# Recommendation tower on one core: an eighth feature by one-hot products, the second layer three tiles behind, dense features placed a tile ahead

## The chip, the cores and the metric

One core of a Trainium2 chip runs the whole kernel. The metric is device time in microseconds (us), the median of several runs. TensorE's clock is granted at one of two levels, 1.2 or 2.4 GHz, and the profile gives the mean as a share of the higher one.

## The reference

For each of 2048 samples, 26 embedding rows of 128 numbers are looked up (tables of 1,000 to 125,000 rows); together with the sample's dense features they make 27 vectors. The network's input holds the dense features, all 351 dot products of pairs of these vectors, and the dense features again; three layers follow.

```python
B, F, D = (2048, 26, 128)
sd = jnp.einsum('bfd,bd->bf', sparse_values, dense_features)
ss = jnp.einsum('bfd,bgd->bfg', sparse_values, sparse_values)
iu, ju = jnp.triu_indices(F, k=1)
z = jnp.concatenate([dense_features, sd, ss[:, iu, ju]], axis=1)
...
h = jnp.concatenate([z, r_dense_features], axis=1)
h = jnp.maximum(h @ W_top1 + b_top1, 0.0)    # 607 -> 512
h = jnp.maximum(h @ W_top2 + b_top2, 0.0)    # 512 -> 256
y = h @ W_top3                               # 256 -> 1
```

All is float32.

## The kernel before

The 2048 samples are 16 tiles of 128, and the tiles are taken in eight pairs: an even tile (u = 0) and an odd one (u = 1). The features are numbered 1 to 26; number f is the table `tbl_{f-1}`. There are two ways to get a feature's vectors, transposed to [128 numbers, 128 samples]:

- **Cold** (19 features, `COLD_GROUPS`, five groups): GpSimd issues an indirect DMA (L323) for each feature and tile, which gathers 128 rows into `rows[u]`; TensorE transposes each (L594) into a PSUM bank `tp`; ScalarE copies a group (`empty_cold`, L496) from there into `feats[u]`.
- **Hot** (7 features with at most 1,250 rows, `HOT_PAIRS`, four groups, the last with one feature): the whole table stays in SBUF, as chunks of K = 125 rows, 8 or 10 chunks each, split into a rounded part and a rest (`split_step`, `parts`). VectorE makes a one-hot matrix for a group and both tiles of a pair (`make_onehot`, L362, one compare a chunk at L381, of 516 columns for two features and 264 for one), and TensorE multiplies it with the chunks (`onehot_products`, L583: two matmuls a chunk and feature, 256 columns). ScalarE copies the result for both tiles (`empty_hot`, L502).

There are two one-hot buffers, so group i + 2 is made once the products of group i are done, and two `tp` banks, which the entries of `BATCHES` take in turn: hot 0, cold 0, hot 1, cold 1, hot 2, cold 2, hot 3, cold 3, cold 4 of the even tile, then cold 0 to 4 of the odd one. The next pair's first two one-hots are made between the even tile's gram copies and the odd one's (`next_ids_and_tiles`, L433).

Each tile then has its **gram**: four halves (HALVES) of eight float32 matmuls, each of which the trace shows as two instructions (L613), into two PSUM buffers in turn. VectorE and ScalarE each copy their part of a half into `dots` (`copy_grams`); half h waits until half h - 2 has been copied. SyncE then issues the DMAs that pack the pairs from `dots` into `z`, the input of the first layer.

The **first layer** of tile t - 2 goes in four chunks between the transposes of tile t (`LAYER1_AFTER`, L109), its Relu on ScalarE (`relu1`, L510) before the gram copies. The **second layer** of tile t - 2 (`layer2`, L639) stands between the first and the second half of tile t's gram, the **third** (`layer3`) after the third half; VectorE's part (`relu2`, L396) stands after its copies of the first half. `place_dense` (L517) puts the dense features of a tile into `feats[u]` on ScalarE, ahead of that tile's copies.

Each engine works through its own instructions in order. `over_pairs` (L218) writes pair 0 out, then the loop over pairs 1 to 6, then pair 7; between pair 0 and the loop TensorE waits for the weights, and VectorE adds the two halves of the dense weights (L461). SyncE loads each hot table into memory that is not needed yet (`staged`, L236), and a load of the weights that uses the same memory waits until the table has been split. `there(t)` is true for a tile that exists, and for every tile in the loop.

## Time and profile before

| | |
|---|---|
| median of 3 runs | 418.91 us (417.99 to 419.11) |
| profiled execution | 419.3 us, span 417.5 us |
| TensorE matmul | busy 365.6 us, 88% |
| TensorE weight load | busy 354.6 us, 85% |
| GpSimd | busy 294.9 us, 71% |
| VectorE | busy 266.7 us, 64% |
| ScalarE | busy 208.5 us, 50% |
| mean granted clock of TensorE | 0.975 |
| chain that ended last | TensorE 58%, VectorE 19%, GpSimd 9%, issue 8%, ScalarE 3% |

The span is that of the instructions; the execution's time is 1.8 us more. The page abbreviates the engines: PE is TensorE's matmuls, PEld its weight loads, DVE VectorE, ACT ScalarE, POOL GpSimd. A shown matmul lasts longer than it keeps the next one waiting, so the starts of neighbouring rows tell what work takes. In rows with a bracket, the bracket is the time that the engine sat idle ahead of the row and what ended it.

### The profile page before, as it was taken

Reading aid. Unit: us, or ns where it says so; the run is one execution under the profiler, and the core shown is the slowest. Engines: PE = TensorE matmul, PEld = TensorE weight load, DVE = VectorE, ACT = ScalarE, POOL = GpSimd, SP = SyncE. Lnnn points to the kernel's source line nnn. Section 1 sums busy time; section 2 is a strip of 40 time slices with the busy share of each in tenths; the row PEclk is TensorE's granted clock in tenths of the full one; section 3 lists DMA queues with packets and bytes.
Section 4 is the critical chain, followed back from the end, with each engine's and each line's share of the span. In section 5 each row is a group of like instructions: output and inputs, shape, how many; then the busy total and the mean of one; then the engine's idle time right before and its main releaser. Section 6 shows DMA issues by size and latency. Waiting matters only on the chain.

```text
span 417.5 us, 8249 instructions
## 1 busy us (share of the span) xinstructions
PE 365.6 (88%) x3058; PEld 354.6 (85%) x3058; DVE 266.7 (64%) x497; ACT 208.5 (50%) x386; POOL 294.9 (71%) x314
## 2 busy tenths in 40 slices
PE   0658837999999998999999998999999998999797
PEld 0657737999889998999889988999889988989696
DVE  5984546935968289735967289735967289725063
ACT  2254645255743584455643583455643583455540
POOL 5877777777777777777777777777777777777110
PEclk9969968899999999999999999999999999999999
DMA  7996122242223322241223322242223322221100
GB/s 201 278 311 206 52 72 58 68 143 55 70 60 68 138 65 60 68 146 51 69 61 82 122 68 58 68 147 51 69 64 99 103 69 57 70 57 52 39 14 7
DMA packets 21248, 37.51 MB, mean 90 GB/s; under 512 B 7465, under 2 KB 13575, under 8 KB 21234
## 3 DMA queue, kind: packets, MB, share of 16 engines
q0 software_dynamic: 9824, 19.97, 17.9%
q1 hardware_dynamic: 11236, 17.29, 13.6%
q8 instruction: 9, 0.15, 0.2%
q10 hardware_dynamic: 174, 0.07, 0.1%
q14 instruction: 5, 0.04, 0.0%
HBM read 34.21 MB, written 0.01 MB: 82 GB/s over the span
## 4 chain that ended last, share of the span: by engine, by line
PE 58%; DVE 19%; POOL 9%; issue 8%; ACT 3%; DMA 1%; DVEq 0%; POOLq 0%
PE tp L583 24%; PE gp L613 19%; DVE onehot L381 14%; POOL rows L323 9%; PE h1p L625 5%; PE h2p L635 4%; DVE dots L345 3%; PE tp L594 3%; ACT feats L494 3%; PE h1p L623 2%; DMA rows<-in_tbl,idx 1%; DVE h L400 1%; PE gp L716 1%; DVE h2w L404 0%; DMA ids_all<-in_ids 0%
## 5 line engine op out<-in xcount | busy, mean ns | idle before, releaser
L323 POOL DMA_INDIRECT rows<-in_tbl,idx x304 | 292.4, 962 | 94.5 <-issue 90.9
L381 DVE TENSOR_SCALAR onehot<-hot_ids,row_of 125x516 fp32r<-125x516 int32 (+1 forms) x272 | 159.3, 659 | 17.8 <-PE tp L583 15.7
L494 ACT ACTIVATE feats<-tp 128x256 f32<-128x256 f32 (+2 forms) x176 | 103.2, 728 | 91.5 <-PE tp L583 80.4
L583 PE MATMUL tp<-onehot,table_part 125*128 125x256 f32 x928 | 123.6, 293 | 22.9 <-DVE table_part L430 19.2
L583 PEld LDWEIGHTS tp<-onehot,table_part 125*128 125x128 f32 x928 | 117.4, 198 | 24.4 <-issue 23.7
L613 PE MATMUL gp<-feats 128*123 128x104 f32 x1024 | 122.1, 275 | 15.9 <-ACT feats L494 9.1
L613 PEld LDWEIGHTS gp<-feats 128*123 128x123 f32 x1024 | 116.0, 191 | 20.3 <-issue 13.3
L494 ACT ACTIVATE dots<-gp 27x208 f32<-27x208 f32 x128 | 76.4, 597 | 85.5 <-PE gp L613 84.7
L345 DVE COPY dots<-gp 27x208 f32<-27x208 f32 x128 | 74.1, 579 | 68.5 <-PE gp L613 67.1
L594 PE MATMUL tp<-ident,rows 128*128 128x128 f32 x304 | 47.0, 277 | 9.0 <-ACT feats L494 4.3
L625 PE MATMUL h1p<-z,w1z 126*128 126x128 f32 x360 | 50.0, 274 | 0.0
L594 PEld LDWEIGHTS tp<-ident,rows 128*128 128x128 f32 x304 | 34.5, 142 | 13.6 <-issue 5.7
L625 PEld LDWEIGHTS h1p<-z,w1z 126*128 126x128 f32 x360 | 45.0, 191 | 0.0
L360 DVE COPY idx<-ids_all 128x26 int32 (+1 forms) x16 | 3.3, 205 | 49.2 <-PE tp L594 46.7
L635 PE MATMUL h2p<-h,w 128*128 128x128 f32 x248 | 30.8, 277 | 1.6 <-ACT h L514 1.2
L635 PEld LDWEIGHTS h2p<-h,w 128*128 128x128 f32 x248 | 29.0, 192 | 1.8 <-ACT h L514 1.4
L623 PE MATMUL h1p<-dense,w1d 128*128 (+1 forms) x120 | 23.2, 275 | 0.0
L623 PEld LDWEIGHTS h1p<-dense,w1d 128*128 128x128 f32 x120 | 18.1, 191 | 0.0
L514 ACT ACTIVATE h<-h1p,vectors 128x128 f32<-128x128 f32 x56 | 15.8, 370 | 0.8 <-PE h1p L625 0.7
L400 DVE TENSOR_SCALAR h<-h2p,vectors 128x128 f32<-128x128 f32 x30 | 9.2, 347 | 7.0 <-PE h2p L635 6.8
L259 POOL DMA_DIRECT2D z<-dots x3 | 1.8, 611 | 16.3 <-ACT dots L494 16.3
L494 ACT ACTIVATE feats<-dense 128x128 f32 (+1 forms) x16 | 7.2, 452 | 0.2
(38 smaller groups left out, 53.9 us busy)
## 6 DMA issues: line engine op xcount, KB each, us to landing
hot_ids<-in_hot_ids SPq DMA_DIRECT2D x7, 912.0 KB
rows<-in_tbl,idx POOLq DMA_INDIRECT x304, 2.5
rows<-in_tbl SPq DMA_DIRECT2D x2, 448.0 KB
dots<-in_tbl SPq DMA_DIRECT2D x2, 448.0 KB
w1z<-in_W_pairs SPq DMA_DIRECT2D x1, 768.0 KB, 9.5
hot_ids<-in_hot_ids SPq DMA_DIRECT2D x1, 652.5 KB
dense<-in_dense_by_tile SPq DMA_DIRECT2D x1, 640.0 KB, 4.0
z<-dots SPq DMA_DIRECT2D x16, 39.0 KB
```

The lines of the kernel that those rows point to most:

```text
L323: pool.indirect_dma_start(rows[u][:, row_at[f] * D:(row_at[f] + 1) * D], None, io[f"tbl_{f - 1}"][:, :], bass.IndirectOffsetOnAxis(idx[u][ ...
L345: last = copy(dst[:, h * HALF:(h + 1) * HALF, :, j], src[j * PAD:j * PAD + NF, :, j * (NF - 1):(j + 1) * (NF - 1)])
L381: made = dve.tensor_scalar(to, found, row_of32[0:K, c:c + 1], None, ALU.is_equal)
L400: dve.tensor_scalar(h2[:, c * P:(c + 1) * P], h2p[:, c * P:(c + 1) * P], b2[:, c:c + 1], 0.0, ALU.add, ALU.max).then_inc(h2_relu, 1)
L494: return act.activation(dst, src, ACT.Copy)
L514: act.activation(h1[:, c * P:(c + 1) * P], h1p[:, c * P:(c + 1) * P], ACT.Relu, bias=b1[:, c:c + 1]).then_inc(h1_relu, 1)
L583: last = pe.matmul(tp[b][:, m * 2 * P:(m + 1) * 2 * P], part[:, rows_at:rows_at + D], onehot[v][:, hots:hots + 2 * P], start=c == 0 and n ...
L594: last = pe.transpose(tp[b][:, m * P:(m + 1) * P], rows[u][:, row_at[f] * D:(row_at[f] + 1) * D], ident[:, :])
L613: last = pe.matmul(gp[h % 2][0:P - PAD + NF, c * P:c * P + PER * (NF - 1)], feats[u][:, b * PAD:(b + PER - 1) * PAD + NF], batch[:, b:b + ...
L623: pe.matmul(out, w1d[:, c * P:(c + 1) * P], dense[:, bass.ds(t * P, P)], start=True, stop=False)
L625: last = pe.matmul(out, w1z[0:zrows[q], q * N1 + c * P:q * N1 + (c + 1) * P], z[u][0:zrows[q], q * P:(q + 1) * P], start=False, stop=q == ...
L635: last = pe.matmul(out, w2[:, q * N2 + c * P:q * N2 + (c + 1) * P], h1[:, q * P:(q + 1) * P], start=q == 0, stop=q == C1 - 1)
```

## The change

Feature 21 moves from the cold groups to the hot ones: the fourth hot group holds 21 and 24, both of ten chunks, and 18 features are gathered. In the even tile the fourth cold group now comes before the fourth hot group. The second layer and the third run for tile t - 3; the second layer stands before the gram. The chunks of the first layer move in the even tile, so that none follows the last transposes. ScalarE's Relu of tile t - 2 waits for the second layer of tile t - 3, whose input has the same memory. The dense features of tile t + 1 are placed after this Relu. VectorE makes only 11 of the 16 compares before the odd tile's gram copies and the other five after them. Pair 1 is written out, and the loop covers pairs 2 to 6.

```diff
-HOT_PAIRS = ((9, 15), (18, 22), (23, 25), (24,))
-COLD_GROUPS = ((1, 2, 3, 4), (5, 6, 7, 8), (10, 11, 12, 13), (14, 19, 20, 21), (16, 17, 26))
+HOT_PAIRS = ((9, 15), (18, 22), (23, 25), (21, 24))
+COLD_GROUPS = ((1, 2, 3, 4), (5, 6, 7, 8), (10, 11, 12, 13), (14, 19, 20), (16, 17, 26))
...
-    BATCHES = []
-    for i in range(NC):
-        if i < NH:
-            BATCHES.append(("hot", i))
-        BATCHES.append((0, i))
-    BATCHES += [(1, i) for i in range(NC)]
+    OF_EVEN = []
+    for i in range(NH):
+        OF_EVEN += [("hot", i), (0, i)]
+
+    OF_EVEN = OF_EVEN[:-2] + [(0, NC - 2)] + [OF_EVEN[-2], (0, NC - 1)]
+    OF_TILE = OF_EVEN, [(1, i) for i in range(NC)]
+    BATCHES = OF_TILE[0] + OF_TILE[1]
...
-    LAYER1_AFTER = (0, 1, 2, 4)
+    LAYER1_AFTER = (1, 3, 5, 6), (0, 1, 2, 4)
     LAYER1_AFTER_LAST = (0, 1, 2, 2)
...
-            with eng.Fori(1, TILES // 2 - 1) as k:
+            pair(1)
+            with eng.Fori(2, TILES // 2 - 1) as k:
                 pair(k)
...
             def copy_grams(u, t):
+                if not there(t + 1):
+                    relu2(t - 3)
                 for h in range(HALVES):
                     dve.wait_ge(gram_ready, HALVES * t + h + 1)
                     copy_gram(copy, u, h, (0, 1)).then_inc(gram_copied_dve, 1)
-                    if h == 0 and there(t - 2) and there(t + 1):
-                        relu2(t - 2)
+                    if h == 0 and there(t - 3) and there(t + 1):
+                        relu2(t - 3)
...
                 if there(2 * k + 2):
-                    for i in range(2):
-                        make_onehot(k + 1, i)
+                    make_onehot(k + 1, 0)
+                    make_onehot(k + 1, 1, 0, 3)
                 next_rows(1, k)
                 copy_grams(1, 2 * k + 1)
+                if there(2 * k + 2):
+                    make_onehot(k + 1, 1, 3)
...
             def relu1(t):
                 act.wait_ge(h1_ready, t + 1)
+                if there(t - 1):
+                    act.wait_ge(h2_ready, t)
...
-                    place_dense(u, t)
-                    for i in range(NC):
-                        if u == 0 and i < NH:
+                        place_dense(0, 0)
+                    for kind, i in OF_TILE[u]:
+                        if kind == "hot":
                             empty_hot(k, i)
...
-                        if i == NC - 2 and not there(t + 1):
+                            continue
+                        empty_cold(k, u, i)
+                        if i == 2 and not there(t + 1):
                             relu1(t - 2)
-                        empty_cold(k, u, i)
                     if there(t - 2) and there(t + 1):
                         relu1(t - 2)
+                    if there(t + 1):
+                        place_dense(1 - u, t + 1)
                     copy_grams(u, t)
...
-                    for i in range(NC):
-                        if u == 0 and i < NH:
+                    after = LAYER1_AFTER[u] if there(t + 1) else LAYER1_AFTER_LAST
+                    for n, (kind, i) in enumerate(OF_TILE[u]):
+                        if kind == "hot":
                             onehot_products(k, i)
-                        if i == NC - 2 and not there(t + 1):
-
-                            layer2(t - 2)
-                        transposes(k, u, i)
-                        if i == 0 and behind:
+                        else:
+                            transposes(k, u, i)
+                        if n == after[0] and behind:
                             layer1_wait(u, k - 1)
+                            if there(t - 3):
+                                layer2_wait(t - 3)
...
+                        if not there(t + 1):
+                            if n == 0:
+                                layer2(t - 3)
+                            if n == 2:
+                                layer3(t - 3)
+                    if there(t - 3):
+                        layer2(t - 3 if there(t + 1) else t - 2)
                     gram_wait(u, k, t)
                     for h in range(HALVES):
                         gram_half(u, t, h)
-                        if behind and there(t + 1):
-
-                            if h == 0:
-                                layer2(t - 2)
-                            if h == 2:
-                                layer3(t - 2)
+                        if h == 2 and there(t - 3) and there(t + 1):
+                            layer3(t - 3)
```

In the even tile the numbers of `LAYER1_AFTER` count all entries, hot and cold: after cold 0, 1, 2 and 3.

## Rows read from the trace of the kernel before

**Rows 1.** The page, costliest groups: busy us, mean ns, idle before, releaser
```profile
L323 POOL DMA_INDIRECT rows<-in_tbl,idx x304 | 292.4, 962 | 94.5 <-issue 90.9
```

**Rows 2.** TensorE in order of time, one pair: start us, us, what, [idle before]
```profile
214.06 4.02 PE L583 MATMUL tp<-onehot,table_part 125*128 125x256 f32 x32
...
219.26 4.07 PE L583 MATMUL tp<-onehot,table_part 125*128 125x256 f32 x32
...
229.67 2.65 PE L583 MATMUL tp<-onehot,table_part 125*128 125x256 f32 x20
...
233.01 0.55 PE L594 MATMUL tp<-ident,rows 128*128 128x128 f32 x3 [0.25 <-ACT feats L494]
...
234.76 1.94 PE L613 MATMUL gp<-feats 128*123 128x104 f32 x16 [0.31 <-ACT feats L494]
236.53 1.97 PE L635 MATMUL h2p<-h,w 128*128 128x128 f32 x16
...
243.71 0.60 PE L594 MATMUL tp<-ident,rows 128*128 128x128 f32 x4
...
245.03 0.60 PE L594 MATMUL tp<-ident,rows 128*128 128x128 f32 x4
...
246.66 0.63 PE L594 MATMUL tp<-ident,rows 128*128 128x128 f32 x4
...
250.75 1.94 PE L613 MATMUL gp<-feats 128*123 128x104 f32 x16 [0.78 <-ACT feats L494]
...
256.91 1.97 PE L613 MATMUL gp<-feats 128*123 128x104 f32 x16 [0.72 <-DVE dots L345]
...
259.32 1.97 PE L613 MATMUL gp<-feats 128*123 128x104 f32 x16 [0.31 <-DVE dots L345]
261.06 4.02 PE L583 MATMUL tp<-onehot,table_part 125*128 125x256 f32 x32
```

**Rows 3.** TensorE in order of time, first looped pair's start, last pair, last grams
```profile
72.25 5.49 PE L583 MATMUL tp<-onehot,table_part 125*128 125x256 f32 x32 [2.30 <-DVE w1d L461]
...
354.89 4.00 PE L583 MATMUL tp<-onehot,table_part 125*128 125x256 f32 x32
...
384.64 0.60 PE L594 MATMUL tp<-ident,rows 128*128 128x128 f32 x4
...
395.58 7.10 PE L613 MATMUL gp<-feats 128*123 128x104 f32 x64 [1.59 <-ACT feats L494]
```

**Rows 4.** VectorE in order of time, the odd tile of that pair
```profile
244.95 10.58 DVE L381 TENSOR_SCALAR onehot<-hot_ids,row_of 125x516 fp32r<-125x516 int32 x16
...
255.85 1.01 DVE L345 COPY dots<-gp 27x208 f32<-27x208 f32 x2
...
258.25 2.09 DVE L345 COPY dots<-gp 27x208 f32<-27x208 f32 x4
```

**Rows 5.** ScalarE in order of time, the same pair
```profile
228.55 1.99 ACT L494 ACTIVATE feats<-tp 128x256 f32<-128x256 f32 x3 [3.16 <-PE tp L583]
...
234.49 1.14 ACT L514 ACTIVATE h<-h1p,vectors 128x128 f32<-128x128 f32 x4
...
245.43 2.98 ACT L494 ACTIVATE feats<-tp 128x512 f32<-128x512 f32 x3
```

**Rows 6.** The chain of waits of the start: start us, us, what
```profile
54.67 3.99 DMA rows<-in_tbl,idx
...
60.66 9.31 PE gp L613 x64
```

**Rows 7.** VectorE in order of time, tile 0
```profile
30.80 1.48 DVE L430 TENSOR_TENSOR table_part<-dots,table_part 125x1280 fp32r<-125x1280 f32 x1
32.24 4.04 DVE L381 TENSOR_SCALAR onehot<-hot_ids,row_of 125x264 fp32r<-125x264 int32 x10
```

**Rows 8.** Stretches: us, busy of each engine, PEclk (granted clock), DMA share, GB/s
```profile
60.60:69.80 9.20, 9.14 (x64) 9.15 (x64) 3.69 (x6) 3.74 (x6) 6.76 (x9) 0.75 0.20 51
```

**Rows 9.** Groups of instructions with shapes apart: busy us, mean ns, idle before
```profile
L381 DVE TENSOR_SCALAR onehot<-hot_ids,row_of 125x516 fp32r<-125x516 int32 x192 | 127.6, 734 | 17.8 <-PE tp L583 15.7 <-DMA hot_ids<-in_hot_ids 2.1
```

More of the change, by code:

```diff
@@ L83, in build @@
     row_at = {f: i for i, f in enumerate(cold)}
-    BATCHES = []
-    for i in range(NC):
-        if i < NH:
-            BATCHES.append(("hot", i))
-        BATCHES.append((0, i))
-    BATCHES += [(1, i) for i in range(NC)]
+    OF_EVEN = []
+    for i in range(NH):
+        OF_EVEN += [("hot", i), (0, i)]
+    OF_EVEN = OF_EVEN[:-2] + [(0, NC - 2)] + [OF_EVEN[-2], (0, NC - 1)]
+    assert NC == NH + 1
+    OF_TILE = OF_EVEN, [(1, i) for i in range(NC)]
+    BATCHES = OF_TILE[0] + OF_TILE[1]
     EACH = len(BATCHES) // 2
@@ L360, in stage_rows, with make_onehot @@
                 copy(idx[u][:, :], ids[:, bass.ds(t * FIELDS, FIELDS)]).then_inc(idx_staged, 1)
-            def make_onehot(k, i):
+            def make_onehot(k, i, first=0, end=None):
                 v, turn = slot_and_turn(k, i)
@@ L378, in make_onehot @@
                     dve.wait_ge(tp_ready[b], before + 1)
-                for c in range(chunks[i]):
+                end = chunks[i] if end is None else end
+                for c in range(first, end):
                     to = onehot[v][:, c * wide[i]:(c + 1) * wide[i]].rearrange("k (r n) -> k r n", r=ROWS)
                     made = dve.tensor_scalar(to, found, row_of32[0:K, c:c + 1], None, ALU.is_equal)
-                made.then_inc(onehot_ready[v], 1)
+                if end == chunks[i]:
+                    made.then_inc(onehot_ready[v], 1)
             dve.sem_inc(gram_copied_dve, 2)
@@ L600, in gram_wait @@
                 pe.wait_ge(dense_placed, t + 1)
-                for i in (NC - 2, NC - 1):
-                    b, turn = bank_and_turn(k, u, i)
+                for kind, i in OF_TILE[u][-2:]:
+                    b, turn = bank_and_turn(k, kind, i)
                     pe.wait_ge(tp_copied[b], turn + 1)
@@ L669, in pair @@
                     behind = there(t - 2)
-                    for i in range(NC):
-                        if u == 0 and i < NH:
+                    after = LAYER1_AFTER[u] if there(t + 1) else LAYER1_AFTER_LAST
+                    for n, (kind, i) in enumerate(OF_TILE[u]):
+                        if kind == "hot":
                             onehot_products(k, i)
-                        if i == NC - 2 and not there(t + 1):
-                            layer2(t - 2)
-                        transposes(k, u, i)
-                        if i == 0 and behind:
+                        else:
+                            transposes(k, u, i)
+                        if n == after[0] and behind:
                             layer1_wait(u, k - 1)
+                            if there(t - 3):
+                                layer2_wait(t - 3)
                         for c in range(C1):
-                            if behind and (LAYER1_AFTER if there(t + 1) else LAYER1_AFTER_LAST)[c] == i:
+                            if behind and after[c] == n:
                                 last = layer1_chunk(u, t - 2, c, h1p[:, c * P:(c + 1) * P])
```

## The prediction

> **What bounds the kernel now.** I read first the costliest groups of the page, then TensorE's instructions in order of time over one pair of tiles, then VectorE and ScalarE beside them, and last the first 72 us. GpSimd issues 304 gathers; each is busy 0.962 us, and 90.9 us of "issue" lies between them (0.30 each), so it needs (292.4 + 90.9) / 304 = 1.26 us a gather and 38 of them, 47.9 us, for a pair [rows 1]. TensorE needs 47.00 us for the pair that starts at 214.06 [rows 2], and 282.64 / 6 = 47.1 on average from 72.25 to 354.89 [rows 3]. The two are equal, yet TensorE does not wait for gathers in the loop: in rows 2 its gaps end with ScalarE (0.25, 0.31, 0.78) and VectorE (0.72, 0.31). GpSimd started early and its lead lasts to the end. So TensorE's own chain sets the loop, and GpSimd is a second limit right beneath it. The brackets understate the gaps: 16 matmuls are shown as 1.94 us, but the next start is 1.77 later (234.76 to 236.53), so each of the five hides another 0.17. One more shows no bracket: the transposes at 246.66 start 1.63 after those at 245.03, where the same work took 1.32 at 243.71, thus 0.31. Together 2.37 + 0.85 + 0.31 = 3.5 us of 47.0 is waiting and 43.5 is work [rows 2].
>
> **Feature 21 to the one-hot products.** The fourth hot group grows from one feature to two of ten chunks. Its 20 matmuls are shown as 2.65 us, less the 0.17 of overlap 2.48, so 20 more cost +2.48 a pair. Two transposes go (21 in both tiles), (0.60 - 0.17) / 4 = 0.11 each: -0.22. A step of four transposes and a layer-1 chunk is 245.03 - 243.71 = 1.32, so the chunk is 0.9. TensorE's work becomes 43.5 + 2.26 = 45.8 [rows 2]. GpSimd needs 36 x 1.26 = 45.4 [rows 1], and no longer the more. VectorE's last ten compares per pair become as wide as the others: 16 wide ones take 10.58 us, 0.66 each [rows 4].
>
> **The waits.** I rebuilt both tiles from those starts, with T = 0 where the even tile's first products start. VectorE: its last gram copies end at T + 1.3 (244.95 - 243.71 for the other tile). Then come five leftover compares of group 1 (to 4.6; TensorE wants them at 5.2, as 219.26 - 214.06 shows), eight of group 2 (to 9.9, wanted at 10.4) and ten of group 3 (to 16.5). With the fourth cold group moved ahead, TensorE wants these at three blocks of 5.2 plus three transposes and a layer-1 chunk, 15.6 + 1.2 = 16.8 [rows 2, 4]. So VectorE has 0.3 to 0.6 us to spare and costs nothing. SyncE loads the next pair's ids only when group 3 is made, at 16.5, and they are wanted at 32.5, 16 us later; I cost that at nothing. Products run 16.8 to 21.8 (40 x 0.124), transposes to 22.1, second layer 1.97 - 0.17 = 1.80 to 23.9 [rows 2]. ScalarE meanwhile empties the hot group and the last cold one: a hot group and a 512-wide copy are together 1.99 [rows 5], and 256 + 128 wide in place of 512 is less, so from 22.0 it ends by 24.0. The second layer now covers what were the 0.25 and 0.31 waits; I leave 0.1. Four gram halves and layer 3 are 4 x 1.77 + 0.15 = 7.2, end at 31.2.
>
> Without the second layer inside the gram the copies lose that cover. VectorE after half 0: copy and second-layer steps 258.25 - 255.85 = 2.40, then a copy of 1.03, 3.4 in all [rows 4]; TensorE does halves 1 and 2 and layer 3 meanwhile, 3.7. With 0.2 of signalling it just fits; I allow 0.1. ScalarE's added wait for the second layer holds back its four Relus (1.14), the placing of the next tile's dense features (now behind them) and the copies of half 0. It opens at gram start + 0.15, the Relus and the placing, one more operation of their width, take about 1.6, half 0 is ready at 1.9, and who waits is half 2 at 3.5, so nothing is late [rows 5]. TensorE's new wait ahead of layer 1, for the Relus of tile t - 3, asks for what ended in the tile before. The odd tile starts at 31.2: placing is off ScalarE's way (its 0.31 wait for a bank goes), 11 compares instead of 16 stand before VectorE's gram copies (10.58 x 11 / 16 = 7.3, ready at 8.8 after the tile's start, and half 0 is ready at 9.3: the 0.72 and 0.31 go), and the second layer covers the 0.78. Work 3 x 1.32 + 0.33 + 0.33 + 0.9 + 1.8 + 7.2 = 14.5, with 0.15 for the last bank and 0.1 at half 3: 14.8 [rows 2, 4]. Pair: 46.0; I take 46.1 against the 46.9 that three undisturbed pairs average ((354.89 - 214.06) / 3) [rows 2, 3]. **Five looped pairs: -0.8 x 5 = -4.0.** The unknown is the waiting that remains, from 0 (45.8) to 1.1 (46.9, nothing gained); 46.1 is nearest the row-by-row count.
>
> The runtime page of the Trainium skill (Runtime: NRT & Kernel Launch, section Instruction fetch mechanics) says that a taken branch to a page of code not at hand stalls the engine for a fetch. Here TensorE's loop end is at 261.06, and that start follows the last gram half by 1.74 us as inside the tile, so the trace shows no such stall; the pair now unrolled would by the page save or cost a fetch, by the row nothing [rows 2].
>
> **The start.** The chain of waits follows GpSimd's gathers from the beginning to the last gather of tile 1, its landing (54.67 + 3.99), and the grams from 60.66, shown as 9.31 us for what takes 7.10 in the last tile [rows 3, 6]. Tile 1 needs 36 gathers by then instead of 38: up to 2 x 1.25 = 2.5 sooner. But VectorE's compares of group 3, ten in 4.04 from 32.24 [rows 7], start 1.5 later (one more 1280-wide table to split, 1.48) and take 6.6: ready at 40.3. Tile 0's grams then start about 7.1 later (5.0 products, transposes and copies 2.1), at 47.4, end at 54.4. Tile 1's third to fifth transposes follow ScalarE's copies (a gram copy as long as VectorE's, 1.0, then 2.98 for three), to 58.8 [rows 4, 5], its last copies to 59.9: the grams start 0.7 us sooner than 60.66, behind ScalarE and no longer behind a gather. The granted clock was 0.75 in this stretch [rows 8], between its levels of 1.2 and 2.4 GHz, and TensorE had waited for a gather until 58.66; 9.31 - 7.10 = 2.2 us is the price. After the change the sparse stretch is 5.5 us with more work in it. Whether it still falls I can't tell: 0 or -2.2, I take -1.1. **Start: -0.7 - 1.1 = -1.8.** The first pair of the weights' stage (72.25: its products took 5.49 for 4.02, clock again) has the same 2.3 us stop before it, so that stays; its waits go and it has no second layer in the even tile: **-0.8** [rows 2, 3].
>
> **The end.** The last even tile has no odd tile's gains behind it: 31.2 against 384.64 - 354.89 = 29.75, **+1.45**. The last tile takes one second layer more, placed after its first transposes. From 384.64 to 395.58 it was 10.94; now layer 1 of the tile ends at 6.7, ScalarE's Relus at 8.0, the second layer at 9.9 and the two last copies at 9.6: 9.9, **-1.05** [rows 3]. What comes after is unchanged.
>
> Sum: -4.0 - 1.8 - 0.8 + 1.45 - 1.05 = -6.2 on a span of 417.5 is 411.3. The profiled execution took 419.3, 1.8 more than its span, so 413.1; the median of the runs, 418.91, is 0.4 under it: **412.8**.
>
> **Rivals.**
> - *The waits only move* (0.16): the copies between the gram halves have lost 1.80 us of cover. If VectorE is late by some 0.4 at half 3 in each tile, a pair is 46.9 and the loop gains nothing: 412.8 + 4.0 = 416.8. For it: the estimate leaves no slack there. Against: in the last tile four halves run in 7.10 with no second layer between [rows 3].
> - *VectorE becomes the bound* (0.09), and the kernel slower: between an odd tile's last gram and group 3 it has 23 compares where TensorE spends 16.8 us. Spaced 0.66 they fit; at the 0.734 us that a single one lasts [rows 9] they end at 1.3 + 16.9 = 18.2 and TensorE waits 1.4 in each of seven pairs, +9.8: 422.6. It decides from 0.675 a compare; slower than 0.3% from about 0.72. Against: 16 in a row really took 0.66 each beside running gathers [rows 4].
> - *All is covered and the clock holds* (0.13): 45.8 a pair (-1.8 over six), the start without a fall (-1.1): 409.9.
> - *GpSimd was the true limit* (0.02): a pair would follow its 36 gathers at 45.4, less than TensorE's work; the case would end at the third.
>
> The SBUF page of the Trainium skill (SBUF — State Buffer, section SBUF: two separate sides) says that a VectorE instruction in a 2-port mode and GpSimd lock each other out. Ten wider compares beside the gathers would lengthen these by it; the gathers last 0.962 on average though compares run beside most of them [rows 1], so the trace does not show it for this instruction.
>
> **Numbers.** Forecast 0.60 (411 to 415), third rival and fourth 0.15, first 0.16, second 0.09. Beyond 0.3% of 418.9, 1.3 us, a change can be told from none. The first rival lies at that edge: half of it counts as the same, and so do mild cases of the second. Faster 0.80, same 0.12, slower 0.08. The range takes in the third rival and the first: 409.5 to 418.
>
> **What would show it.** Right: a pair of 46.1; no bracket over 0.2 before the gram halves; 36 gathers a pair with pauses before the tile's first; compares of group 3 ending just before their products. Wrong: products waiting for compares (second rival), half 3 waiting for VectorE (first), tile 1's grams later than 60.7. It would also be wrong if the added table landed after 31 us, as the compares of group 3 then start later.

## The result, and the profile after

The changed kernel takes 416.45 us, the kernel before 418.91, medians of 19 runs each; the ratio is 0.9939, 95% interval 0.9922 to 0.9957. It is faster by 0.6%, clear of the 0.3% that can be told from nothing, but by 2.5 us where 6.1 were forecast. One of the 19 runs of the changed kernel took 492.66 us at a mean granted clock of 0.747, where the others have 0.971 to 0.979; the ratio leaves it out. The profiled execution took 415.97 us with a span of 414.2, against 419.3 and 417.5: 3.3 less.

The page of the changed kernel, its engine line and two of its costliest groups:

```profile
span 414.2 us, 8478 instructions
...
PE 378.8 (91%) x3202; PEld 371.7 (90%) x3202; DVE 287.4 (69%) x498; ACT 210.3 (51%) x387; POOL 280.2 (68%) x298
...
L327 POOL DMA_INDIRECT rows<-in_tbl,idx x288 | 277.6, 964 | 93.8 <-issue 85.0
L386 DVE TENSOR_SCALAR onehot<-hot_ids,row_of 125x516 fp32r<-125x516 int32 x272 | 180.4, 737 | 2.3 <-DMA hot_ids<-in_hot_ids 1.7
```

GpSimd still needs (277.6 + 85.0) / 288 = 1.26 us a gather [rows 1], now for 36 a pair. VectorE's compares are all 516 wide, and almost nothing idles before them: 2.3 us where it was 17.8 [rows 9].

TensorE in order of time over one pair (start us, us, what, idle before), which answers to [rows 2]:

```profile
212.60 4.00 PE L598 MATMUL tp<-onehot,table_part 125*128 125x256 f32 x32
...
229.45 5.01 PE L598 MATMUL tp<-onehot,table_part 125*128 125x256 f32 x40
...
234.63 1.95 PE L650 MATMUL h2p<-h,w 128*128 128x128 f32 x16
236.48 5.38 PE L628 MATMUL gp<-feats 128*123 128x104 f32 x48
...
241.99 1.97 PE L628 MATMUL gp<-feats 128*123 128x104 f32 x16
...
246.51 0.63 PE L609 MATMUL tp<-ident,rows 128*128 128x128 f32 x4
...
251.44 5.30 PE L628 MATMUL gp<-feats 128*123 128x104 f32 x48
...
257.06 1.97 PE L628 MATMUL gp<-feats 128*123 128x104 f32 x16 [0.18 <-DVE dots L349]
258.80 4.02 PE L598 MATMUL tp<-onehot,table_part 125*128 125x256 f32 x32
```

The pair lasts 258.80 - 212.60 = 46.20 us. No bracket is left before either gram, before half 2 or before the third transposes; 0.18 stands before half 3 of the odd tile, and 246.51 is 1.39 after the transposes before it (245.12) where 1.32 would be work alone. VectorE beside it [rows 4]:

```profile
214.17 15.23 DVE L386 TENSOR_SCALAR onehot<-hot_ids,row_of 125x516 fp32r<-125x516 int32 x23
...
245.04 7.29 DVE L386 TENSOR_SCALAR onehot<-hot_ids,row_of 125x516 fp32r<-125x516 int32 x11
...
253.34 1.25 DVE L349 COPY dots<-gp 27x208 f32<-27x208 f32 x2 [0.92 <-PE gp L628]
```

It makes 23 compares in one go, from 214.17 to 229.40, and the fourth hot group's products start at 229.45: VectorE is done just as it is wanted. In the odd tile it makes 11, and is ready for half 0 at 252.4, before the half is (253.34). GpSimd now pauses once in each of the pairs 3 to 6, for 0.81 to 1.56 us, so it no longer works without a stop; the prediction named such pauses as a sign of being right.

The start, TensorE in order of time [rows 3, 6]:

```profile
41.03 5.01 PE L598 MATMUL tp<-onehot,table_part 125*128 125x256 f32 x40 [0.65 <-DVE onehot L386]
...
47.96 7.10 PE L628 MATMUL gp<-feats 128*123 128x104 f32 x64 [1.59 <-ACT feats L503]
...
59.44 0.87 PE L609 MATMUL tp<-ident,rows 128*128 128x128 f32 x3 [0.46 <-ACT feats L503]
61.40 9.28 PE L628 MATMUL gp<-feats 128*123 128x104 f32 x64 [1.08 <-ACT feats L503]
...
72.69 5.57 PE L598 MATMUL tp<-onehot,table_part 125*128 125x256 f32 x32 [2.02 <-DVE w1d L470]
...
98.22 7.10 PE L628 MATMUL gp<-feats 128*123 128x104 f32 x64 [1.59 <-ACT feats L503]
...
120.14 4.00 PE L598 MATMUL tp<-onehot,table_part 125*128 125x256 f32 x32
```

In the kernel before, the second pair started here:

```profile
120.53 4.00 PE L583 MATMUL tp<-onehot,table_part 125*128 125x256 f32 x32
```

ScalarE in the start of the changed kernel: the rounding of the added table, and the copies that tile 1's transposes wait for (columns as above):

```profile
31.37 1.27 ACT L503 ACTIVATE table_part<-dense 125x1280 fp32r<-125x1280 f32 x1 [2.63 <-DMA dense<-in_tbl]
...
56.37 3.61 ACT L503 ACTIVATE feats<-tp 128x512 f32<-128x512 f32 x5
```

VectorE's compares of groups 2 and 3 in tile 0 [rows 7], then those of group 2 in the kernel before:

```profile
26.25 5.34 DVE L386 TENSOR_SCALAR onehot<-hot_ids,row_of 125x516 fp32r<-125x516 int32 x8
...
34.32 6.65 DVE L386 TENSOR_SCALAR onehot<-hot_ids,row_of 125x516 fp32r<-125x516 int32 x10
```

```profile
25.53 5.35 DVE L381 TENSOR_SCALAR onehot<-hot_ids,row_of 125x516 fp32r<-125x516 int32 x8
```

Two stretches; PEclk, the granted clock, is the number behind the five busy times [rows 8]:

```profile
61.40:70.70 9.30, 9.28 (x64) 9.10 (x64) 3.79 (x8) 3.73 (x7) 6.86 (x9) 0.76 0.23 60
72.70:78.00 5.30, 5.30 (x32) 5.30 (x32) 5.21 (x8) 0.00 (x0) 3.78 (x5) 0.68 0.29 77
```

And the end, the last pair's start, the last tile's and its grams [rows 3]:

```profile
351.27 4.00 PE L598 MATMUL tp<-onehot,table_part 125*128 125x256 f32 x32
...
382.38 0.60 PE L609 MATMUL tp<-ident,rows 128*128 128x128 f32 x4
...
392.33 7.03 PE L628 MATMUL gp<-feats 128*123 128x104 f32 x64
```

Term by term, in the two profiled executions:

| term | forecast | measured | how |
|---|---|---|---|
| start of pair 1 | -1.8 | +0.44 | 72.69 against 72.25 |
| pair 1 | -0.8 | -0.83 | 120.14 - 72.69 = 47.45 against 48.28 |
| pairs 2 to 6 | -4.0 | -3.23 | 351.27 - 120.14 = 231.13 against 234.36 |
| last even tile | +1.45 | +1.36 | 382.38 - 351.27 = 31.11 against 29.75 |
| last tile to its grams | -1.05 | -0.99 | 392.33 - 382.38 = 9.95 against 10.94 |
| after that | 0 | -0.05 | 21.87 against 21.92 |
| sum | -6.2 | -3.3 | |

### The profile page after: what moved, and what is told of

It reads as the page before. It is cut to its first block, busy times and chain, and to the rows that moved or that the text cites. A ratio compares the mean times of both kernels' runs of the same rounds, so it can differ in the third digit from the quotient of the medians.

```text
span 414.2 us, 8478 instructions
## 1 busy us (share of the span) xinstructions
PE 378.8 (91%) x3202; PEld 371.7 (90%) x3202; DVE 287.4 (69%) x498; ACT 210.3 (51%) x387; POOL 280.2 (68%) x298
## 4 chain that ended last, share of the span: by engine, by line
PE 77%; DVE 11%; DMA 4%; issue 3%; ACT 3%; SPq 1%; DVEq 0%
PE tp L598 29%; PE gp L628 21%; PE h1p L640 9%; PE tp L609 7%; PE h2p L650 6%; DVE onehot L386 5%; DMA dots<-in_tbl 4%; DVE dots L349 4%; PE h1p L638 3%; ACT feats L503 2%; DVE h L406 1%; SPq L284 1%; DVE table_part L437 1%; PE gp L735 1%; DVE h2w L410 1%
## 5 line engine op out<-in xcount | busy, mean ns | idle before, releaser
L327 POOL DMA_INDIRECT rows<-in_tbl,idx x288 | 277.6, 964 | 93.8 <-issue 85.0
L386 DVE TENSOR_SCALAR onehot<-hot_ids,row_of 125x516 fp32r<-125x516 int32 x272 | 180.4, 737 | 2.3 <-DMA hot_ids<-in_hot_ids 1.7
L598 PE MATMUL tp<-onehot,table_part 125*128 125x256 f32 x1088 | 143.0, 292 | 22.3 <-DVE table_part L437 19.4
L598 PEld LDWEIGHTS tp<-onehot,table_part 125*128 125x128 f32 x1088 | 136.8, 197 | 23.9 <-issue 20.2
L628 PE MATMUL gp<-feats 128*123 128x104 f32 x1024 | 118.2, 274 | 5.4 <-ACT feats L503 4.3
L628 PEld LDWEIGHTS gp<-feats 128*123 128x123 f32 x1024 | 114.4, 191 | 7.5 <-issue 5.0
L503 ACT ACTIVATE dots<-gp 27x208 f32<-27x208 f32 x128 | 75.5, 590 | 45.7 <-PE gp L628 44.7
L609 PE MATMUL tp<-ident,rows 128*128 128x128 f32 x288 | 45.5, 277 | 4.4 <-ACT feats L503 4.1
L609 PEld LDWEIGHTS tp<-ident,rows 128*128 128x128 f32 x288 | 32.9, 142 | 7.3 <-issue 6.6
```

The lines of the kernel that those rows point to most:

```text
L327: pool.indirect_dma_start(rows[u][:, row_at[f] * D:(row_at[f] + 1) * D], None, io[f"tbl_{f - 1}"][:, :], bass.IndirectOffsetOnAxis(idx[u][ ...
L386: made = dve.tensor_scalar(to, found, row_of32[0:K, c:c + 1], None, ALU.is_equal)
L503: return act.activation(dst, src, ACT.Copy)
L598: last = pe.matmul(tp[b][:, m * 2 * P:(m + 1) * 2 * P], part[:, rows_at:rows_at + D], onehot[v][:, hots:hots + 2 * P], start=c == 0 and n ...
L609: last = pe.transpose(tp[b][:, m * P:(m + 1) * P], rows[u][:, row_at[f] * D:(row_at[f] + 1) * D], ident[:, :])
L628: last = pe.matmul(gp[h % 2][0:P - PAD + NF, c * P:c * P + PER * (NF - 1)], feats[u][:, b * PAD:(b + PER - 1) * PAD + NF], batch[:, b:b + ...
```

## Experiments on the loop

All times are medians, with the ratio to the kernel before and its 95% interval. The changed kernel's median is 416.45 us. Each run has its label in brackets. A trace is of one execution, while the median is of several.

**Feature 21 alone** (e1_hot_only). Of the kernel before, only the groups:

```diff
-HOT_PAIRS = ((9, 15), (18, 22), (23, 25), (24,))
+HOT_PAIRS = ((9, 15), (18, 22), (23, 25), (21, 24))
...
-..., (14, 19, 20, 21), (16, 17, 26))
+..., (14, 19, 20), (16, 17, 26))
```

> The kernel before with feature 21 moved to the one-hot products and nothing else. Theory (TensorE's own chain is the limit, and the new order is what pays): 20 more products a pair are +2.48 and two transposes less -0.22, so a pair goes from 46.9 to 49.2 or a little more, as VectorE's 18 wide compares end at 16.0 us of the even tile where 15.6 is wanted; with the later start about 418.9 + 7 x 2.3 + 1 = 436 us. Rival (gathers were the limit before, 38 x 1.25 = 47.5 a pair): two fewer gathers pay for the products, 417 to 420.

445.94 us, ratio 1.063 (1.057 to 1.068). TensorE in order of time:

```profile
228.66 4.00 PE L583 MATMUL tp<-onehot,table_part 125*128 125x256 f32 x32
...
244.77 5.00 PE L583 MATMUL tp<-onehot,table_part 125*128 125x256 f32 x40 [0.35 <-DVE onehot L381]
...
250.89 0.55 PE L594 MATMUL tp<-ident,rows 128*128 128x128 f32 x3 [0.79 <-ACT feats L494]
```

The theory's side, but by 27 us in place of 17. A pair takes 50.1 (the next starts at 278.77) where 49.2 was expected: the compares are late by 0.35, as expected, and the last transposes now wait 0.79 for ScalarE where they waited 0.25, since the copies of two features stand in the way of the bank. The start costs more too: pair 1 begins at 76.81, 4.6 later than before, where 1 was allowed. So the new order is not a refinement of the move; without it the move costs 6%.

**The new order alone** (e2_order_only). Of the changed kernel, the two lines above reversed (19 gathered, 7 by one-hot products).

> The changed kernel with feature 21 gathered as before (19 gathered, 7 by one-hot products); all of the new order stays. Theory (GpSimd is a second limit right beneath TensorE): TensorE's work falls to 46.2 - 2.3 = 44.0 a pair, but 38 gathers need 47.5 and the last one is issued at 387 as before, so TensorE now waits for gathers in the later pairs and the time is 416 to 419 us. Rival (TensorE alone sets the time): 416.5 - 7 x 2.3 = 400.5 us.

416.55 us, ratio 0.993 (0.990 to 0.996): the theory, and the same time as the changed kernel. TensorE in an odd tile, and GpSimd's last gather:

```profile
343.01 0.90 PE L609 MATMUL tp<-ident,rows 128*128 128x128 f32 x3 [2.99 <-DMA rows<-in_tbl,idx]
```

```profile
387.91 0.94 POOL L327 DMA_INDIRECT rows<-in_tbl,idx  x1 [0.30 <-issue]
```

TensorE waits 2.99 us for the rows of the fifth cold group; such waits of 2 to 3 us stand in the odd tile of every pair from the third (k = 2) to the seventh (k = 6). The last gather is issued at 387.91, in the kernel before at 387.46. A pair takes 47.6 (212.34 to 259.90), the pace of 38 gathers and more than the 46.9 of before; pairs 2 to 6 together lose 5.2. In the trace the gain lies in the start (-0.6), in pair 1 (-3.5), ahead of which the gathers still were, and in the last two tiles (-0.9 and -1.0). So the limit right beneath TensorE, which the prediction named, is there, and the order alone takes the same time as the whole change.

**Compares** (e5_compares16). All 16 ahead of the odd grams, as before:

```diff
-                    make_onehot(k + 1, 1, 0, 3)
+                    make_onehot(k + 1, 1)
...
-                if there(2 * k + 2):
-                    make_onehot(k + 1, 1, 3)
```

> The changed kernel with all 16 compares of the next pair's groups 0 and 1 ahead of the odd tile's gram copies again, and none after them. Theory (VectorE reaches the odd grams late otherwise): it is ready at 1.3 + 10.6 + 0.2 = 12.1 us of the odd tile, half 0 is ready at 9.3, so half 2 waits about 2.1 us and half 3 about 0.5 more in six pairs: +13 to +16, 430 to 432 us. Rival (the split of the compares does nothing, since the second layer's move alone took the waits away): 416.5 us.

439.56 us, ratio 1.049 (1.040 to 1.059): above the theory's range. TensorE in one odd tile:

```profile
262.52 2.53 PE L626 MATMUL gp<-feats 128*123 128x104 f32 x16 [1.78 <-DVE dots L349]
...
265.17 3.61 PE L626 MATMUL gp<-feats 128*123 128x104 f32 x16
268.48 4.95 PE L596 MATMUL tp<-onehot,table_part 125*128 125x256 f32 x32
```

Half 2 waits 1.78 for VectorE, where about 2.1 was expected. Then the last half, 1.77 elsewhere, takes 3.31 to the next start, and the next products 4.95 for 4.0: the clock fell after this gap. The stretches of a pair without such a fall and of one with it (PEclk is the number after the busy times):

```profile
170.00:218.00 48.00, 45.87 (x400) 45.11 (x400) 33.76 (x60) 24.96 (x48) 34.50 (x37) 1.00 0.28 81
...
268.00:319.00 51.00, 49.13 (x402) 48.46 (x402) 33.93 (x60) 25.08 (x48) 33.91 (x37) 0.94 0.27 75
```

A pair is 48.3 us at full clock (170.07 to 218.35) and 51.0 with the fall (268.48 to 319.45). So a wait of 1.8 us can cost some 2.7 more. In the trace three of the five looped pairs show the fall, two do not.

**The fourth hot group ahead of the fourth cold one** (e6_swap_back), with `LAYER1_AFTER = (1, 3, 5, 7)` in the even tile:

```diff
-    OF_EVEN = OF_EVEN[:-2] + [(0, NC - 2)] + [OF_EVEN[-2], (0, NC - 1)]
+    OF_EVEN += [(0, NC - 1)]
```

> The changed kernel with the fourth hot group ahead of the fourth cold one in the even tile again (a chunk of layer 1 follows the cold group). Theory (VectorE's compares of group 3 end just when the products want them, at 16.8 us of the even tile): the products want them 1.2 sooner, so TensorE waits about 1.2 us more for compares and about 0.3 for the copies before the gram, in seven pairs: +8 to +10, 425 to 427 us. Rival (VectorE has room and only the copies before the gram matter): under +3, below 419.5 us.

426.98 us, ratio 1.021 (1.018 to 1.023), in the theory's range. The wait is for compares:

```profile
234.96 5.01 PE L598 MATMUL tp<-onehot,table_part 125*128 125x256 f32 x40 [1.17 <-DVE onehot L386]
```

A looped pair takes 47.5, 1.3 more, all of it this wait; none for the copies before the gram came with it. Five such pairs are 6.5 of the 10.5 us, and the last even tile is 1.2. Pair 1 takes no more than it did but starts 2.8 later in this execution; 1.5 of that is tile 0's 40 products, which took 6.52 and not 5.01, the clock. The theory had seven equal pairs and nothing at the start.

**The dense features in their own tile** (e7_dense_back), `place_dense(u, t)` at the start of the tile and not after the Relus:

> The changed kernel with the dense features placed on ScalarE at the start of their own tile, as before. Theory (placing stood in the way of the copy that frees a bank for the odd tile's third transposes): a wait of 0.3 comes back in the odd tile of six or seven pairs: +2, 418.5 us. Rival (the place is indifferent): 416.5 within 0.7.

418.41 us, ratio 0.998 (0.994 to 1.001). That is 2.0 over the changed kernel as expected, with an interval that leaves room on both sides; the trace settles it for the loop. The third transposes of the odd tile come 1.64 after the second, where it is 1.39 in the changed kernel:

```profile
294.63 0.60 PE L606 MATMUL tp<-ident,rows 128*128 128x128 f32 x4
...
296.27 0.63 PE L606 MATMUL tp<-ident,rows 128*128 128x128 f32 x4
```

A pair takes 46.5 (262.07 to 308.59) and not 46.2.

**One compare more** (e8_one_more), into a spare tile after group 3:

```diff
+                if i == 3:
+                    made = dve.tensor_scalar(spare_to, found, row_of32[0:K, 0:1], None, ALU.is_equal)
                 if end == chunks[i]:
                     made.then_inc(onehot_ready[v], 1)
```

> The changed kernel with one more compare of 516 columns (0.66 us, into a spare tile) on VectorE after each one-hot of group 3. Theory (in the changed kernel VectorE's compares end within 0.1 us of the start of group 3's products): TensorE waits 0.6 us more in each of eight pairs: +4 to +5, 421 us. Rival (as predicted, VectorE has 0.3 us or more to spare there): at most +0.36 x 8 = +2.9, and nothing if it had 0.66: 416.5 to 419.4 us.

421.57 us, ratio 1.007 (1.004 to 1.010). That is 5.1 more. A looped pair takes 46.9, 0.67 more, the whole of a compare: nothing of it was covered, and VectorE had no room there. TensorE waits for it:

```profile
234.04 4.99 PE L602 MATMUL tp<-onehot,table_part 125*128 125x256 f32 x40 [0.51 <-DVE spare L390]
```

Pair 1 takes no more than without it (47.4) and the last even tile 0.6 more, so the eight compares did not cost the same each. The rest lies in the start, where the 40 products of tile 0 took 7.78 in this execution.

**The second layer between the first and second half of the gram again** (e12_layer2_in_gram), three tiles behind:

```diff
-                    if there(t - 3):
-                        layer2(t - 3 if there(t + 1) else t - 2)
+                    if not there(t + 1):
+                        layer2(t - 2)
                     gram_wait(u, k, t)
...
+                        if h == 0 and there(t - 3) and there(t + 1):
+                            layer2(t - 3)
```

> The changed kernel with the second layer between the first and the second half of the gram again, still three tiles behind. Theory (ahead of the gram it covers the copies, and the Relus that wait for it are out of the way): TensorE waits again before both grams (0.4 and 0.7), and ScalarE, held by the Relus until 3.6 us into the gram, copies half 0 late, so half 2 waits about 1.0; +2.5 to +3.5 in each of six pairs, 431 to 438 us. Rival (the place is indifferent since the work is the same): below 420 us.

444.49 us, ratio 1.060 (1.056 to 1.065), more than expected; a pair takes 50.6. TensorE, even tile and odd:

```profile
248.12 1.94 PE L628 MATMUL gp<-feats 128*123 128x104 f32 x16 [1.62 <-ACT feats L503]
...
254.57 1.94 PE L628 MATMUL gp<-feats 128*123 128x104 f32 x16 [1.00 <-ACT dots L503]
...
264.77 1.94 PE L628 MATMUL gp<-feats 128*123 128x104 f32 x16 [0.45 <-ACT feats L503]
...
271.28 1.94 PE L628 MATMUL gp<-feats 128*123 128x104 f32 x16 [1.06 <-DVE dots L349]
```

Half 2 waits 1.00 for ScalarE, as expected, and 1.06 for VectorE in the odd tile, whose gram waits 0.45 where 0.7 was expected. The even gram waits 1.62 where 0.4 was expected: after the hot group's products only three transposes are left to hide its copies and those of the last cold group. In the changed kernel the second layer's place ahead of the gram is worth 4.4 us a pair, more than all the waits of the old order (3.5). ScalarE's Relu waits for this layer here, which it did not in the old order, so the figure is not the layer's place alone.

## Experiments on the start

**The added table split last** (e3_split_later). ScalarE copies the first cold group before it rounds the table of feature 24; VectorE makes group 3's one-hot before it splits that table:

```diff
-                    for f in HOT_PAIRS[i]:
-                        split_step(hot.index(f))
+                    split_step(2 * i)
+                    if i == 2:
+                        split_step(2 * i + 1)
                     make_onehot(0, i)
+                    if i == 3:
+                        split_step(2 * i + 1)
```

> The changed kernel, only the start altered: VectorE makes the one-hot of group 3 before it splits the added table, and ScalarE copies the first cold group before it rounds that table. Theory (VectorE's compares of group 3 set the start): they start 1.4 us sooner, group 3's products begin at 39.6 in place of 41.0, tile 0's grams at 46.6 in place of 48.0, and the time falls by 1.4 to 415.1 us. Rival (the landing of the added table at 31.3 sets the start): the products of feature 24 still end at about 45.9 and the time stays at 416.5.

415.82 us, ratio 0.989 (0.984 to 0.995): the interval takes in both 415.1 and 416.5, so the time decides nothing. In the trace the products start only 0.5 sooner, as the tables before landed 0.9 later in this execution (0.5 and 0.9 are the 1.4 that the theory expects), and take 6.52 where the changed kernel's took 5.01, at a fallen clock:

```profile
40.51 6.52 PE L602 MATMUL tp<-onehot,table_part 125*128 125x256 f32 x40 [0.83 <-DVE onehot L386]
```

**Added work in TensorE's gaps** (e4_busy) in tile 1 and before pair 1 (`keep_busy(n)` issues n matmuls of the identity with itself):

```diff
+                        if isinstance(t, int) and t == 1:
+                            keep_busy((0, 7, 1, 2, 5)[n])
...
             def weights_here():
+                keep_busy(9)
                 pe.wait_ge(w1d_ready, 1)
```

> The changed kernel with matmuls of the identity with itself (into h1p, which is not in use yet) in TensorE's gaps in tile 1 and in the stop before pair 1: work that is added for its own sake. Theory (the granted clock fell because of these gaps): the grams of tile 1 take 7.1 in place of 9.3 and the first products of pair 1 take 4.0 in place of 5.6, so the time falls by up to 2.2 + 1.6 = 3.8, to 412.7 us. Rival (the grams of tile 1 are slow for another reason, such as the gathers or compares beside them): no gain, and up to 1 us more for the added matmuls.

413.41 us, ratio 0.984 (0.980 to 0.989): 3.0 less than the changed kernel.

```profile
56.93 1.73 PE L646 MATMUL h1p<-ident 128*128 128x128 f32 x14
...
62.30 7.09 PE L628 MATMUL gp<-feats 128*123 128x104 f32 x64
...
71.46 4.02 PE L598 MATMUL tp<-onehot,table_part 125*128 125x256 f32 x32
```

The grams of tile 1 take 7.09 for 9.28 and the first products of pair 1 take 4.02 for 5.57, 3.7 in all. The granted clock of the grams is 1.00, the level of 2.4 GHz:

```profile
62.30:69.20 6.90, 6.90 (x65) 6.90 (x65) 4.06 (x8) 3.74 (x7) 5.07 (x7) 1.00 0.25 64
```

VectorE's and ScalarE's copies and the gathers ran beside them in both kernels (VectorE busy 4.06 here and 3.79 there, ScalarE 3.74 and 3.73), and the compares end within 0.4 us of the grams' start in both, so none of these was the reason. The gain comes although tile 0's 40 products took 6.46 here for 5.01 in the trace of the changed kernel. The Trainium skill (TensorE: Matmul & The Clock Gate, Part 1) says that the throttled state is the default and that activity releases it; this run agrees, 1.00 against 0.76.

**Gathered 19, with the same added work** (e10_order_busy).

> e2_order_only (19 gathered) with the added matmuls of e4_busy. Theory (its later tiles are bound by the rate of the gathers, which does not depend on TensorE): what the start gains is lost to gathers, the last of which is issued at 388 again; 415.5 to 416.5 us. Rival (the wait for gathers is a fixed cost in a tile): it gains as e4_busy did, 3.0, and takes 413.5 us.

416.94 us, ratio 0.994 (0.991 to 0.996): nothing gained, where the changed kernel gained 3.0. Pair 1 starts at 70.44, 1.2 sooner than without the added work, and the gathers hold the end: the last is issued at 387.81. In tile 1 TensorE still waits 1.48 and 2.65 for gathered rows here, and the grams take 8.11 at a granted clock of 0.86, not 7.09 at 1.00. The four together:

| | start as it is | added work in tile 1 |
|---|---|---|
| 19 gathered | 416.55 | 416.94 |
| 18 gathered | 416.45 | 413.41 |

So the eighth one-hot feature brings nothing while the start is as it is, and 3.5 us once the start is shorter.

**The added table's load left out** (e11_no_load).

> The changed kernel without the load of the table of feature 24: its two split steps run on feature 21's table instead. What is left out is that one load of 0.64 MB. Theory (VectorE's order sets the start, not the landing at 31.3): group 3's compares still start at 33.5 to 34.3, as they follow two splits, and the time is 416.5 less 0.3 to 0.8. Rival (the landing is what made the start late): ScalarE's wait of 2.6 and TensorE's of 0.9 go and the time is 414.5 to 415 us.

417.16 us, ratio 0.994 (0.991 to 0.998), no gain. Tile 0's third and fourth products:

```profile
32.22 3.99 PE L599 MATMUL tp<-onehot,table_part 125*128 125x256 f32 x32 [0.77 <-issue]
...
40.27 7.44 PE L599 MATMUL tp<-onehot,table_part 125*128 125x256 f32 x40 [2.31 <-DVE onehot L387]
```

ScalarE's wait is gone and the third products start 2.4 us sooner (32.22 for 34.61), yet the fourth's only 0.8 sooner (40.27 for 41.03); here they took 7.44, the clock again. From the start of group 2's compares to that of group 3's it is 8.07 us here (25.49 to 33.56) and 8.07 in the changed kernel (26.25 to 34.32), so VectorE's order sets that stretch and the added table's own landing costs nothing. The 0.8 comes from an earlier table: ScalarE begins to round that of feature 25, the last that group 2 needs, at 23.23 and not at 23.99. In the four traces without the added load (before, e2, e10 and this one) that was at 22.4 to 23.7, in the others but e9 at 23.3 to 25.0. So the added load may slow the tables ahead of it; that was not tested apart from the spread between executions.

**All of it** (e9_busy_all): the later split, the added work, and such matmuls in tile 0's gaps too.

```diff
+                        if isinstance(t, int) and t < 2:
+                            keep_busy(((0, 30, 0, 2, 0, 3, 3, 0, 7), (0, 7, 1, 2, 5))[t][n])
...
+            keep_busy(36)
```

> The changed kernel with the altered start of e3_split_later and the added matmuls of e4_busy, and with such matmuls in the gaps of tile 0 too (36 before the first products, 30 between the first cold group and the second products, 15 in later gaps). Theory (the start's time is the order of VectorE's work plus the clock): the fourth hot group's products run at 5.0 in place of 6.5, from 39.6, tile 0's grams start at 46.6, pair 1 at 68.5 to 69, against 71.5 in e4_busy; 410 to 411 us. Rival (the landings of the tables set the start, at either clock): as e4_busy, 413.4 us.

411.05 us, ratio 0.981 (0.978 to 0.985): at the upper edge of the theory's range, and faster than both kernels. Four of the six times are 410.4 to 411.4; the other two are 413.4 and 413.7, the rival's time, and the profiled execution is one of these. Its mean granted clock is 1.0, against 0.975. Tile 0's grams:

```profile
49.13 7.10 PE L632 MATMUL gp<-feats 128*123 128x104 f32 x64
```

They start at 49.13, where the theory has 46.6, and pair 1 at 71.47, no sooner than in e4_busy: the 36 matmuls held tile 0's first products until 15.12, and its tables landed late (the rounding of feature 25's began at 26.55, not at 23.99). In this execution the landings did set the start, as the rival has it. No trace shows the faster ones, and the interval overlaps with that of e4_busy, so what the later split and tile 0's matmuls bring apart from the rest stays open.

## Why the forecast was wrong, point by point

**The direction and the loop's mechanism held; the start and the size did not.** Of the 3.65 us between 412.8 and 416.45, the table above holds 2.9. The rest is that the forecast took off the 0.4 by which the profiled execution of before lay over its median, while that of after lay 0.5 under its own, which a sum made against one execution can't know. (413.1 less 0.4 is 412.7, not 412.8.)

**The step that failed is the start**, forecast as -1.8 and measured as +0.44, 2.2 of the 2.9. It had three parts. *Tile 0*: the compares of group 3 were to start at 33.7 and started at 34.32; tile 0's grams began at 47.96 for a forecast 47.4. The added split cost the 1.4 or so that was allowed; the 0.6 is that the tables ahead landed later, so that group 2's compares began at 26.25 and not at 25.53. *Tile 1*: the grams were to start at 59.9 and started at 61.40. Besides the 0.6 from tile 0, ScalarE's three copies began at 56.37, where the forecast allows for about 55.5 (47.4, 7.1 of grams and 1.0): I took ScalarE's last gram copies to be as long as VectorE's, 1.0, and it was 1.3 from their start to that of the next copy (55.09 to 56.37). The last transposes waited for these copies until 59.44 and took 0.87 for 0.5. *The clock*: I took half of 2.2 as saved, for want of a row to decide by. It fell as before (0.76, where 0.75 was granted before) and the grams took 9.28 for 9.31. From their start to pair 1's it was 11.29 us for 11.59, so 0.3 was saved and not 1.1. Of the 2.2, then, 1.4 is the later start of tile 1's grams, and 0.8 is the saving by the clock that did not come. e4_busy shows that the price was real, and that it was the gaps: tile 1 had less of them, and still enough. The 38 gathers did bind the start before, as forecast; that limit went, and ScalarE's copies came in its place 0.7 us later instead of 0.7 sooner. Two signs that the prediction named as wrong came true: tile 1's grams began later than 60.7, and the added table landed after 31 us (its rounding began at 31.37 behind a DMA), though e11_no_load shows that this landing cost nothing by itself. All this is read from one trace of each kernel. In e5 and e12, whose start is the same, pair 1 began at 72.09 and 74.21, so the +0.44 is uncertain by more than its own size.

**Pairs**: forecast 46.1 for the looped ones, measured 46.2, 0.8 short over the five. The removal of 0.25, 0.31, 0.78, 0.72 and 0.31 went as worked out, and e5, e6, e7 and e12 each bring back a wait where the prediction tied one to that part. Two sizes were off. VectorE's room at group 3 was forecast as 0.3 and is none: its compares begin 1.57 after the pair's start, not 1.3, and e8_one_more pays in full in every looped pair. And half 3 waits more than the 0.1 allowed: three halves and layer 3 take 5.51 (236.48 to 241.99) and 5.62 (251.44 to 257.06) where the last even tile needs 5.38 (375.19 to 380.57), so 0.13 and 0.24; VectorE's chain of copy, second-layer steps and copy had no slack, as the first rival said.

**Pair 1**: -0.83 for a forecast -0.8, but by luck. The prediction says that its waits go and that it has no second layer in the even tile; by its own terms that second layer alone would be another -1.8 beside the looped pair's -0.8. What it left out is that nothing then covers the copies: the even gram of pair 1 waits 1.59 (98.22), and the two nearly cancel.

**Last even tile, last tile**: within 0.1 each.

**The rivals.** *The waits only move* did not happen: of the cover that the gram lost, only those 0.13 and 0.24 show in the loop; in pair 1, without a second layer, the wait did move, as 1.59. *VectorE becomes the bound* was nearer than its price: the compares kept their 0.66 and it stayed level with TensorE, and one compare more made the kernel slower than before. *All is covered and the clock holds* failed by the clock, and by pairs of 46.2 and not 45.8; e9_busy_all, which holds the clock by added work, takes 411.05 where 409.9 was worked out. *GpSimd was the true limit* had 2 in 100: it was not for the kernel as changed, but e2_order_only and e10_order_busy show that it would have been for the new order without the move. That the new order alone could bring as much as the whole should have been seen from the two limits.

**The range**, 409.5 to 418, held the time; the forecast in it was too low because the start entered at the middle of what I could not decide, and each of its parts then came out on the slow side.

## To carry to other kernels

When a chain is shortened, work out the next two limits with their numbers before choosing what to move: here TensorE (46.2), VectorE (level with it) and the gathers (45, or 47.5 with one more feature) stood within some 3%, and one half of the change alone brought all of its gain while the other alone lost 6%. A gap in TensorE's work costs its length and can cost the granted clock after it; in the start of the changed kernel matmuls that compute nothing gave 3 us, more than the whole rearrangement, and nothing where the gathers were the limit. Take the start of a kernel apart as carefully as its loop, with the engine that comes next named for every wait that goes.

## What the runs showed that I had not expected

- The clock's fall in the start is not the same from run to run: with the same work in tile 0, the 40 products of its fourth group took 5.01 us in the trace of the changed kernel, 4.99 in e5, 6.42 in e7, 6.46 in e4 and 6.53 in e12 (6.52 in e3 and 7.44 in e11, whose start differs a little), and 4.99 in e9, where TensorE had been kept busy. Starts of single traces therefore can't be compared to better than some 1.5 us. Much of the spread of single times around a median may come from it; that was not tested apart.
- The clock also falls inside the loop, at e5_compares16's wait of 1.8 us, in some pairs (51.0 us) and not in others (48.3).
- ScalarE starts a copy from PSUM 1.30 us after the start of a pair of gram copies (243.99 to 245.29), and started the placing, whose source is SBUF, 1.02 after (243.91 to 244.93 in the kernel before). The placing, 0.48 long, therefore held the copies behind it up by only some 0.2 (they began 1.52 after the gram copies, not 1.30).
